# Two-layer feature interaction: second layer in 14 steps, right operands shared by two left ones, fewer repeated rows

## What was changed

- `layer2` goes from six consecutive steps to 14 steps of a tile's 28, with one to four matrices of W1 in each; the last tile has eight steps. G holds six chunks instead of four, so that a tile's part may wrap around, and outputs are copied in one or two pieces.
- Four right operands per chunk are loaded (R, two sets); three of them are used with two left operands each, shifted by 0 and by 3 rows. ACT copies two left operands per chunk, in place of one; each has one PSUM bank. The products go to Z, four buffers, instead of back over the right operand.
- The rows of a tile are followed by 19 repeated ones in DRAM, in place of 117; right operands repeat rows by reading them two or three times. Tile 0's rows are written in three parts as gathers end, and its repeats come from SBUF.
- X1 holds one chunk per buffer, XB three chunks; their transfers are issued per chunk. The one-hot tables are laid out so that the eight candidates of an element are adjacent, and the mask is bfloat16.

```diff
-OFF = (4, 7, 10, 13, 16, 19, 0)
-J = len(OFF)
+SHIFT = (0, 3)
+OFF = (5, 11, 17, 19)
+NRT = len(OFF)
+SIDE = (0, 0, 0, 0, 1, 1, 1)
+PART = (0, 1, 2, 3, 0, 1, 2)
+J = len(SIDE)
...
-HT_AT = (13, 18, 24, 31)
-G_AT = ((15, 15, 16, 16), (20, 20, 21, 21), (26, 26, 27, 27), (33, 33, 34, 34))
-X1_AT = 5
-OFF_AT = (1, 8)
+HT_AT = (10, 17, 24, 31)
+G_AT = ((12, 12, 13, 13), (19, 19, 20, 20), (26, 26, 27, 27), (33, 33, 34, 34))
+X1_AT = 4
+OFF_AT = (0, 2)
...
-L2_AT = (37, 38, 39, 40, 41, 42)
-L2_END = (7, 14, 21, 27, 33, 39)
+L2_AT = (36, 37, 38, 39, 42, 43, 44, 45, 46, 49, 50, 51, 52, 53)
+L2_N = (3, 3, 1, 2, 4, 4, 4, 1, 2, 4, 4, 4, 1, 2)
...
-        XB = sb("XB", [P, 2, NB, P // NB, FX], F32R)
-        G = sb("G", [P, FX, P])
+        XB = sb("XB", [P, 2, NB, NXB * NG, FX], F32R)
+        G = sb("G", [P, FX, NGB * CB])
...
-            def load_right(n):
...
-                at_least(sp, zl_done, n - NZ + 1)
-                sp.dma_start(Z[0:ROWS[j], n % NZ, :],
-                             xq[t, OFF[j]:OFF[j] + ROWS[j], c:c + COLS]).then_inc(right_loaded[n % NZ], 16)
+            def load_right(u, k):
...
+                at_least(sp, z_done, J * (u - 2) + LAST_USE[k])
+                times = 2 if k == 3 else ROT
+                sp.dma_start(R[0:F * times, n % NR, :],
+                             xq[t, OFF[k]:OFF[k] + F, c:c + COLS].unsqueeze(0).broadcast_to((times, F, COLS))
+                             ).then_inc(right_loaded[n % NR], 16)
...
-            def copy_left(u):
-                act.wait_ge(left_loaded[u % 2], 16 * ROT * (u // 2 + 1))
-                at_least(act, z_done, J * (u - 1))
-                A(lp[u % 2][0:FULL, :], LEFT[0:FULL, u % 2, :], ACT.Copy).then_inc(left_copied, 1)
+            def copy_left(u, s):
+                act.wait_ge(left_loaded[s][u % 2], 16 * (u // 2 + 1))
+                at_least(act, z_done, J * (u - 1) + ENDS[s])
+                A(lp[s][0:FULL, :], LEFT[0:FULL, s, u % 2, :], ACT.Copy).then_inc(left_copied[s], 1)
...
             def drain_g(u, g):
...
-                at_least(act, l2_filled, u // CPT)
-                b = u % CPT * CB + NB * g
+                at_least(act, l2_filled, (u - NGB) // CPT + 1)
+                b = u % NGB * CB + NB * g
...
-                TT(z, lp[u % 2][0:ROWS[j], :], z, ALU.mult).then_inc(z_done, 1)
+                at_least(dve, zl_done, n - NZ + 1)
+                TT(Z[0:ROWS[j], n % NZ, :], lp[s][0:ROWS[j], :], R[0:ROWS[j], k % NR, :], ALU.mult).then_inc(z_done, 1)
...
-                TT(TMP.rearrange("p (f l d) -> p f l d", f=4, l=LO),
-                   xt[:, :].rearrange("p (f l d) -> p f l d", f=4, l=LO),
-                   mask.unsqueeze(3).broadcast_to((P, 4, LO, D)), ALU.mult).then_inc(off_masked, 1)
+                TT(TMP.rearrange("p (f d l) -> p f d l", f=4, l=LO),
+                   xt[:, :].rearrange("p (f d l) -> p f d l", f=4, l=LO),
+                   mask.unsqueeze(2).broadcast_to((P, 4, D, LO)), ALU.mult).then_inc(off_masked, 1)
```

More of the change, by code:

```diff
@@ L41 @@
 ROT = 3
-OFF = (4, 7, 10, 13, 16, 19, 0)
-J = len(OFF)
+SHIFT = (0, 3)
[4 more added lines that the diff above has]
+J = len(SIDE)
 FULL = ROT * F
-ROWS = (FULL,) * (J - 1) + (2 * F,)
-PERIODS = 4
-QROWS = PERIODS * F
+ROWS = tuple(2 * F if k == 3 else FULL for k in PART)
+MORE = 19
+QROWS = F + MORE
 NS = NU * J
 SPT = CPT * J
-NZ = 15
+ENDS = tuple(max(j for j in range(J) if SIDE[j] == s) + 1 for s in range(2))
+LAST_USE = tuple(max(j for j in range(J) if PART[j] == k) + 1 for k in range(NRT))
+NR = 2 * NRT
+NZ = 4
 NH = 6
+NXB = 3
+NGB = 6
 EV = 4
-HT_AT = (13, 18, 24, 31)
-G_AT = ((15, 15, 16, 16), (20, 20, 21, 21), (26, 26, 27, 27), (33, 33, 34, 34))
-X1_AT = 5
-OFF_AT = (1, 8)
+HT_AT = (10, 17, 24, 31)
+G_AT = ((12, 12, 13, 13), (19, 19, 20, 20), (26, 26, 27, 27), (33, 33, 34, 34))
+X1_AT = 4
+OFF_AT = (0, 2)
 OUT1_AT = 35
-L2_AT = (37, 38, 39, 40, 41, 42)
-L2_END = (7, 14, 21, 27, 33, 39)
+L2_AT = (36, 37, 38, 39, 42, 43, 44, 45, 46, 49, 50, 51, 52, 53)
+L2_N = (3, 3, 1, 2, 4, 4, 4, 1, 2, 4, 4, 4, 1, 2)
+L2_LAST = (36, 37, 38, 39, 40, 41, 42, 43)
+L2_LAST_N = (5, 5, 5, 5, 5, 5, 5, 4)
+FIRST = ((0, MORE), (MORE, 31), (31, F))
 TOP1, TOP2 = 512, 256
@@ L92, in dlrm @@
         X = sb("X", [P, 2, F * D])
-        X1 = sb("X1", [P, 2, 2, 2 * NG, FX], F32R)
-        LEFT = sb("LEFT", [P, 2, COLS])
+        X1 = sb("X1", [P, 2, 2, NG, FX], F32R)
+        LEFT = sb("LEFT", [P, 2, 2, COLS])
+        R = sb("R", [P, NR, COLS])
         Z = sb("Z", [P, NZ, COLS])
@@ L112, in dlrm @@
         ZT = sb("ZT", [P, 2, B])
-        DT = sb("DT", [DROWS, BC], F32R)
         IDF = sb("IDF", [P, P])
         IOTA = sb("IOTA", [P, 1 + LO])
-        OB = sb("OB", [P, 8 * COLS])
+        OB = sb("OB", [P, 6 * COLS])
         TB = OB[:, 0:1536].bitcast(BF16).rearrange("p (x k) -> p x k", x=3)
[L121 to L124, removed]
+        MASK = OB[:, 1536:2048].bitcast(BF16).rearrange("p (n l) -> p n l", l=LO)
+        HIB = OB[:, 2048:2560].bitcast(BF16)
+        TMP = OB[:, 2560:3072]
         WT1 = OB[:, 0:1024].rearrange("p (q m) -> p q m", q=2)
[L129 to L144, removed]
+        W0S = G[:, :, :].rearrange("p f b -> p (f b)")[:, 0:2 * J * HID].rearrange("p (o t h) -> p o t h", o=2, h=HID)
+        WT2S = R[:, 0:2, :].rearrange("p a (b m) -> p (a b) m", m=TOP2)
+        WTDS = R[0:DROWS, 2, :]
+        TBS = R[0:HI, 3:5, :].rearrange("p a c -> p (a c)")
+        TR1 = R[0:HI, 5:7, :].rearrange("p a c -> p (a c)")
+        TR2 = Z[0:HI, 0:2, :].rearrange("p a c -> p (a c)")
+        IDT = Z[:, 2, 0:P].bitcast(I32)
+        HII = Z[:, 2, P:2 * P].bitcast(I32)
+        HIF = Z[:, 2, 2 * P:2 * P + P // 2].bitcast(BF16)
+        IDL = Z[:, 3, 0:P].bitcast(I32)
+        LOI = Z[:, 3, P:2 * P].bitcast(I32)
+        LOF = Z[:, 3, 2 * P:3 * P]
+        M1 = R[:, 0:2, :]
+        M2 = R[:, 2:4, :]
+        YS = R[0:1, 4, :]
         M1H = ZH[:, 0:4, :]
@@ L150, in dlrm @@
         WT1L = W0L[:, :, :].rearrange("p (q a) h -> p q (a h)", q=2)
+        DT = X1[0:DROWS, :, :, :, :].rearrange("p u s g f -> p (u s g f)")[:, 0:BC]
         acc = [ctx.enter_context(nc.psum_tensor(f"acc{n}", [P, COLS], F32)) for n in range(2)]
@@ L160, in dlrm @@
         gathered = [sem(f"gathered{s}") for s in range(2)]
+        first_gathered = [sem(f"first_gathered{k}") for k in range(len(FIRST))]
         s_ids, s_tab, s_in, s_w, s_top = (sem(n) for n in (
@@ L171, in dlrm @@
         xq_written, xq_ready = sem("xq_written"), sem("xq_ready")
-        left_loaded = [sem(f"left_loaded{s}") for s in range(2)]
-        left_copied = sem("left_copied")
+        left_loaded = [[sem(f"left{s}_loaded{k}") for k in range(2)] for s in range(2)]
+        left_copied = [sem(f"left{s}_copied") for s in range(2)]
         x1_filled, x1_high, x1_low = sem("x1_filled"), sem("x1_high"), sem("x1_low")
-        xb_loaded = [sem(f"xb_loaded{s}") for s in range(2)]
-        right_loaded = [sem(f"right_loaded{s}") for s in range(NZ)]
+        xb_loaded = [sem(f"xb_loaded{s}") for s in range(NXB)]
+        right_loaded = [sem(f"right_loaded{s}") for s in range(NR)]
         z_done, zh_done, zl_done, z_used = sem("z_done"), sem("zh_done"), sem("zl_done"), sem("z_used")
@@ L203, in spread_at, with blocks @@
             return [u] if m % J == X1_AT and u < NU else []
+        def blocks(t):
+            k = CPT * t % NGB
+            if k + CPT <= NGB:
+                return G[:, :, k * CB:k * CB + P], ((0, P, 0),)
+            two = G[:, :, :].rearrange("p f (a n) -> p f a n", a=3)[:, :, 0:3:2, :]
+            return two, ((0, P // 2, P // 2), (P // 2, P, 0))
         def onehot_at(m):
@@ L213, in layer2_at @@
         def layer2_at(m):
-            return [(t, n) for n, at in enumerate(L2_AT) for t in range(NT) if SPT * t + at == m]
+            out = []
+            for t in range(NT):
+                steps, counts = (L2_AT, L2_N) if t < NT - 1 else (L2_LAST, L2_LAST_N)
+                for n, at in enumerate(steps):
+                    if SPT * t + at == m:
+                        out.append((t, sum(counts[:n]), sum(counts[:n + 1])))
+            return out
         def mlp_at(m):
@@ L226, in load_hib, with rows_of, write_first @@
             def load_hib(t):
-                at_least(sp, oh_done, t)
+                at_least(sp, off_filled, NQ * t)
                 sp.dma_start(HIB[0:HI, :], hibd[t:t + 1, :].broadcast_to((HI, NOFF * P))).then_inc(hib_loaded, 16)
+            def rows_of(t, row, first, end):
+                return (xq[t, row:row + end - first, :].rearrange("f (b d) -> b f d", d=D),
+                        X[:, t % 2, first * D:end * D].rearrange("p (f d) -> p f d", d=D))
+            def write_first():
+                for k, (first, end) in enumerate(FIRST):
+                    if k == 0:
+                        sp.wait_ge(off_done, NQ)
+                    sp.wait_ge(first_gathered[k], 16 * (end - max(first, NOFF)))
+                    sp.dma_start(*rows_of(0, first, first, end)).then_inc(xq_written, 16)
```

(152 more changed lines are left out.)

16 lines of the change are left out of this document (8 added, 8 removed).

## The program it belongs to

```python
e = stack([tbl_f[ids[:, f]] for f in range(39)], axis=1)      # 2048 x 39 x 16, float32
x0 = h = e
for W in (W0, W1):                                            # W0: 128 x 39*39, W1: 128 x 39*128
    h = einsum('bfd,bqd,hfq->bhd', x0, h, W.reshape(128, 39, -1))
    outs.append(h)
z = sum(concatenate(outs, axis=1), axis=2)                    # 2048 x 256
y = relu(relu(concatenate([z, dense_ctx], 1) @ W_top1 + b1) @ W_top2 + b2) @ W_top3
```

## Where the time went without the edit

| what | value |
|---|---|
| median of 3 runs | 1036.86 us (1026.94 to 1037.99) |
| profiled execution | 1037.82 us, span 1036.0 us |
| PE busy | 840.7 us, 81% |
| DVE busy | 704.2 us, 68% |
| ACT busy | 519.3 us, 50% |
| POOL busy | 507.3 us, 49% |
| DMA | 163.78 MB, mean 158 GB/s |
| left operand to PSUM (ACT, L357) | 64 of 592 ns |
| one-hot sums (DVE, L513) from 400 to 890 us | 16 of 1035 ns |

### Its profile

One profiled execution on the slowest core, in us unless ns is written; L12 is line 12 of the kernel. 1 busy time (PEld: TensorE's weight loads), 2 busy tenths in 40 slices (PEclk: granted clock), 3 DMA queues, 4 the chain that ended last, 5 costly groups with the idle time before them and its releaser, 6 DMA issues.

```text
span 1036.0 us, 14659 instructions
## 1 busy us (share of the span) xinstructions
PE 840.7 (81%) x4480; PEld 680.5 (66%) x4480; DVE 704.2 (68%) x1144; ACT 519.3 (50%) x1052; POOL 507.3 (49%) x500
## 2 busy tenths in 40 slices
PE   1117788888979798989888898979798979888898
PEld 0015577676858586767767676858686767676675
DVE  3528676777777777778787777777777777776222
ACT  2014455555555546455555545555556455556444
POOL 6777777757473737373746557473747200000000
PEclk9998788797989888898989797988888898989999
DMA  6288877586887778777877786867778767740000
GB/s 210 49 198 164 209 147 215 141 183 170 177 186 164 191 169 189 175 191 152 205 158 168 182 191 163 190 179 169 196 166 191 162 184 171 213 128 21 5 5 1
DMA packets 183415, 163.78 MB, mean 158 GB/s; under 512 B 104252, under 2 KB 122276, under 8 KB 182440
## 3 DMA queue, kind: packets, MB, share of 16 engines
q1 hardware_dynamic: 167464, 158.75, 58.3%
q0 software_dynamic: 15872, 4.09, 8.5%
HBM read 147.12 MB, written 20.49 MB: 162 GB/s over the span
## 4 chain that ended last, share of the span: by engine, by line
PE 44%; DVE 20%; issue 12%; ACT 8%; DMA 7%; SPq 5%; POOL 3%; ACTq 0%; DVEq 0%
DVE ZL L485 9%; PE gl L645 8%; DVE Z L479 8%; PE acc L598 6%; PE acc L599 5%; PE acc L600 5%; DMA xq<-X 4%; PE turn L636 4%; ACT HTH L379 3%; POOL X L345 3%; SPq L264 3%; PE turn L638 3%; PE turn L637 3%; DMA LEFT<-xq 2%; PE xt L617 2%
## 5 line engine op out<-in xcount | busy, mean ns | idle before, releaser
L345 POOL DMA_INDIRECT X<-tbl,idx x496 | 507.1, 1022 | 303.3 <-DMA idx<-ids 155.7
L363 ACT ACTIVATE ZH<-Z 117x512 fp32r<-117x512 f32 (+1 forms) x448 | 281.1, 631 | 366.3 <-DVE Z L479 360.4
L479 DVE TENSOR_TENSOR Z<-lp,Z 117x512 f32<-117x512 f32 (+1 forms) x448 | 305.7, 682 | 18.0 <-DMA Z<-xq 18.0
L485 DVE TENSOR_TENSOR ZL<-Z,ZH 117x512 fp32r<-117x512 f32 (+1 forms) x448 | 306.3, 684 | 15.8 <-ACT ZH L363 15.5
L598 PE MATMUL acc<-ZH,W0H 117*128 117x512 f32 (+1 forms) x448 | 222.9, 498 | 50.3 <-DVE ZL L485 50.1
L599 PE MATMUL acc<-ZL,W0H 117*128 117x512 f32 (+1 forms) x448 | 196.2, 438 | 0.0
L600 PE MATMUL acc<-ZH,W0L 117*128 117x512 f32 (+1 forms) x448 | 194.1, 433 | 0.0
L636 PE MATMUL turn<-XB,HTH 128*128 128x320 f32 x256 | 103.7, 405 | 96.2 <-ACT G L385 68.5
L645 PEld LDWEIGHTS gl<-G,W 128*128 128x128 f32 x1248 | 152.1, 192 | 7.3 <-issue 0.9
L645 PE MATMUL gl<-G,W 128*128 128x128 f32 x1248 | 156.7, 276 | 0.0
L598 PEld LDWEIGHTS acc<-ZH,W0H 117*128 117x128 f32 (+1 forms) x448 | 98.7, 220 | 76.1 <-DVE ZL L485 41.7
(11 more groups left out here) (86 smaller groups left out, 566.3 us busy)
## 6 DMA issues: line engine op xcount, KB each, us to landing
Z<-xq SPq DMA_DIRECT2D x384, 234.0 KB
xq<-xq SPq DMA_DIRECT2D x16, 936.0 KB
LEFT<-xq SPq DMA_DIRECT2D x192, 78.0 KB
XB<-X SPq DMA_DIRECT2D x256, 40.0 KB
Z<-xq SPq DMA_DIRECT2D x64, 156.0 KB
X<-tbl,idx POOLq DMA_INDIRECT x496
xq<-X SPq DMA_DIRECT2D x16, 312.0 KB, 8.4
OB<-hibd SPq DMA_DIRECT2D x16, 250.0 KB
```

Source lines behind the costliest of these rows:

```text
L345: nc.gpsimd.indirect_dma_start(out=X[:, t % 2, i * D:(i + 1) * D], out_offset=None, in_=tables[f], in_offset=bass.IndirectOffsetOnAxis(ap= ...
L363: A(ZH[0:ROWS[j], n % NH, :], Z[0:ROWS[j], n % NZ, :], ACT.Copy).then_inc(zh_done, 1)
L479: TT(z, lp[u % 2][0:ROWS[j], :], z, ALU.mult).then_inc(z_done, 1)
L485: TT(ZL[0:ROWS[j], n % NH, :], Z[0:ROWS[j], n % NZ, :], ZH[0:ROWS[j], n % NH, :].bitcast(F32), ALU.subtract).then_inc(zl_done, 1)
```

## Measured

New time over old: 1.549, so slower.

The changed kernel takes 1604.36 us (median of 4 runs, 1601.75 to 1605.22), the one before 1037.42 us in the same comparison: a ratio of 1.549, 95% interval 1.538 to 1.560. It moves a quarter fewer bytes (120.27 MB against 163.78) and takes half as long again.

The account below looks back on a forecast made before the run. The prediction took PE and DVE to share the bound by turns in the repeating part. From 1036.9 us it took 76 for the spread and 5 for the repeat, and added 6 for copies: 962 us, 80% range 918 to 1012.

Parts of the forecast that it names:

- the fewer bytes: Fewer bytes moved, like sums read contiguously, act on engines and queues that end few waits: counted as nothing.
- strongest way to a slower kernel: Evenly but not fully loaded PE keeps clock 0.78: 58 us a tile, about 1070 us; slower by over 1%: chance 0.06.
- The spread second layer: Second-layer matmuls put into steps where PE has gaps: 5.4 us less per tile, over 14.1 tiles about 76 us.
- The step behind it: Per tile, idle PE time falls from 7.3 to about 4 us; clock rises from 0.87 to about 0.91.
- The 64 more left copies: ACT's added left-operand copies, 592 ns each, 38 us in all, beside drains PE waits for: 6 us charged.
- The shorter repeat: Ahead of the second tile, repeat shrinks from 117 rows to 19 and fewer bytes compete: about 5 us saved.

## Review

### Why the prediction was wrong

**Forecast and measurement.** 962 us (918 to 1012) was forecast, 1604.36 us measured, against 1037.42 before.

**The main cause.** A chunk's six operand loads were rewritten as one transfer each that reads 39 rows three (or two) times, its outermost dimension having three (or two) entries. The loads moved at 80 GB/s, one of 234 KB in about 3.0 us, and once a few were under way each further one held SyncE's queue as long: the median issue of a right operand took 2.99 us in place of 0.38. The queue's issues then filled 21.7 us of a chunk without a gap in the chunk read, where a chunk took about 14 us before. Cut into transfers of 39 rows, with the same bytes, order and buffers, the changed kernel took 1102.1 us: that gives back 502 of the 567 us lost. The same form put alone into the kernel before raised that from 1036.1 to 1842.9 us. That only a few DMA engines move such a transfer is inferred from the DMA share, 0.23 where three of sixteen would be 0.19; no view shows single engines.

The Trainium skill, "DMA: Bandwidth & Descriptors", section "Rules for kernel authors", names this case: "an outermost dim of size c < 16 — e.g. a leading zero-stride broadcast of c copies — confines the whole DMA to at most c engines". The trace agrees in kind, with 80 GB/s for the three times 39 rows against 245 GB/s in a stretch full of loads before.

**The step that failed.** The prediction put the rewritten loads at nothing: it said of the fewer bytes that they "act on engines and queues that end few waits; I count nothing". It counted the loads by their bytes, and took the smaller number for something that can only help. It didn't ask how the new access pattern is moved, and nowhere named a danger in fewer repeated rows; its strongest way to a slower kernel was TensorE's clock, at 1070 us. The clock did fall, to a mean of 0.74 between 300 and 900 us from 0.88 before, but PE then stood for 283.4 of the 600 us at waits for left operands; the loads alone, cut into 39 rows, brought the clock back to 0.87.

**The spread second layer, forecast at 76 us.** The direction held, the size did not. With the spread, and the earlier turns that go with it, the kernel before, cut to 11 product buffers, took 1107.3 us, without it, same buffers, 1126.4: 19 us. The step behind it, that idle PE time falls from 7.3 to 4 us a tile and the clock rises from 0.87 to 0.91, took PE's gaps for missing work. In that pair idle PE time went from 10.6 to 10.2 us a tile, with the clock at 0.83 in both. In the changed kernel with its loads and its step order mended a tile took 54.6 us, PE idle for 6.2 of them at clock 0.88. Many of PE's gaps are waits for ACT's drain or DVE's remainder, and these stayed; that a moved matmul can't fill such a gap is argued, not shown.

**The 64 more left copies, charged at 6 us beside the drains.** What made the drains late was the order of steps, which the prediction didn't count. The change turned each chunk's X rows just ahead of its inner products, and PE waited for the drain of G once per chunk (75.5 us in 600, against 47.6 in the kernel before). With the loads and the store relieved, moving that turn by one step took the kernel from 1075.1 to 1024.6 us and this wait to 32.6 us, with all the copies in place. That DVE and ACT stood at two waits in a row ahead of the drain is read from one chunk of a trace. What the copies cost by themselves no run shows.

**The shorter repeat, forecast at 5 us.** The size held: with the loads cut into 39 rows, the second tile's first left operand landed at 106.7 us, against 111.5 before.

**The remaining 65 us** beyond the slow transfers thus have two shown parts, each measured on top of the edits before it. Seven issues less per chunk, with rows repeated in DRAM again, gave 34 us (1102.1 to 1068.4). Issuing the store and the repeat earlier gave nothing (1075.1 us). The step order then gave 50 us. With all these edits the changed kernel is 1.2% faster than the one before, so the idea has a gain, some 12 us where 75 were forecast. How the rest divides is open: the spread was not tried with 15 buffers, nor the new layout of the one-hot sums or tile 0's rows in three parts alone. The sums did get shorter, 686 ns in place of 1035.

### What to carry to other kernels

When a change rewrites a transfer, cost it by the shape of both sides and not by its bytes: an outermost dimension of three cost six to eight times the queue time here, and three transfers of 39 rows were far cheaper than one of three times 39. Look at the issuing queue's own timeline: here issues without a gap, each as long as such a transfer takes to move, showed that the queue was the limit, while the DMA engines were busy for 0.23 of their time. Before filling an engine's gaps with moved work, see what ends each gap, and give an experiment that must give up buffers its own control: the spread that looked like a loss of 71 us was a gain of 19.

### What the runs showed of the hardware that was not expected

- One load of 234 KB as three times 39 rows moves at 80 GB/s, and from about the fifth such load on each holds the issuing queue for 3.0 us and more (the first four went out in 0.7 to 0.9 us each); as 117 rows it is issued in 0.38 us in the median, as three loads of 39 rows in three times 0.37.
- Other transfers in the same queue pay for it: the first block transfer behind such loads took 3.1 us to issue, the following ones 0.59; left operands of 39 rows landed after 9 to 10 us behind them, where they took 2.4 to 3.1 us before.
- A DVE sum over eight adjacent values took 686 ns, over eight values at a distance of 16 elements 1035 ns, for the same 128x512 input.
